# Expert stages: the first weight tile and three activation tiles of each stage left unsplit, their products in full fp32

## The chip, the cores and the metric

One Trainium2 chip, a program on 8 cores, each of which takes one batch entry of 256 tokens by 256 features through the same eight blocks with the same weights. The time is the device time of the slowest core in microseconds (us).

## The reference

Eight residual blocks follow one another. Four of them are mixtures of experts, of two forms, each run twice; these are what the change touches:

```python
def _L0_ffn_ref(h, router_w, w_gate, w_up, w_down, sh_gate, sh_up, sh_down, sh_gate_w):
    E, K = (16, 4); I_MOE, I_SH = (176, 704)
    probs = softmax(h @ router_w.T)
    top_vals, top_idx = top_k(probs, K); top_vals = top_vals / top_vals.sum(-1)
    comb = zeros((N, E)).at[arange(N)[:, None], top_idx].add(top_vals)
    y = einsum('eni,eih->enh', silu(h @ w_gate) * (h @ w_up), w_down)
    routed = einsum('enh,ne->nh', y, comb)
    shared = silu(h @ sh_gate) * (h @ sh_up) @ sh_down
    return routed + sigmoid(h @ sh_gate_w) * shared

def _L1_ffn_ref(x, gate_w, w1, w2, w3, sw1, sw2, sw3):   # 8 experts, top 2, no gate on the shared part
    ...

x = x + attention_a0(ln(x)); x = x + L0_ffn(ln(x)); x = x + retention(ln(x)); x = x + L0_ffn(ln(x))
x = x + attention_a1(ln(x)); x = x + L1_ffn(ln(x)); x = x + state_space(ln(x)); x = x + L1_ffn(ln(x))
```

All inputs and the output are fp32.

## The kernel before

**Stages.** `program` runs eight blocks one after the other. Blocks 2 and 4 are `ffn_block` with T = 28 tiles (SHARED = 6 of them of the shared expert, gated), blocks 6 and 8 the same function with T = 14 (SHARED = 3). A tile is 128 hidden units: of the gate and up matrices 4 blocks of 128 x 128 each side (2 x KC, KC = 2), and of the down matrix 128 x 256. Its weights are 768 columns, 384 KB.

**Split products.** A product in near-full precision is made of three in the format fp32r: each operand is split into a rounded part (high) and a rest (low). `pe_three` (L208 to L210) issues high x high, low x high, high x low on TensorE. For the weights, ScalarE rounds a tile (`high`, L755, to `w_h`) and GpSimd subtracts (`low`, helper L215, to `w_l`). For the hidden tile, ScalarE rounds it (`high_hidden`, L767) and VectorE subtracts (`low_hidden`, L841). For the stage's input x, the same happens once (`x_h`, `x_l`).

**Buffers.** Raw weights lie in a ring of RING = 6 slots; the first six tiles of a stage are loaded by the stage before (`Loads.start`, L99, a burst of one-tile DMAs followed by the one-hot table). The synchronous engine's queue (SP) reloads a slot (L673): tile t waits for `w_low` of tile t - 6, the moment when the raw tile has been rounded and subtracted. Split weights have SPLITS = 7 slots, PSUM banks for gate/up are 4, hidden slots 4.

**Order on the engines**, written out by hand:

- TensorE: transposes of x, logits, a wait for `x_low`, `gate_up` of tiles 0 to 3, then for each t: `gate_up(t + 4)`, in the routed part `broadcast(t + 2)` (the routing share of tile t + 2 spread over the partitions, L699), `project(t)` (hidden times down matrix, accumulated in `out`). `gate_up(t)` waits for `w_low` of t and for the PSUM bank of tile t - 4; `project(t)` for `hidden_low` of t.
- ScalarE: `high(0)`, copies of x, `high(1)`, `high(2)`, the router's exp, `high(3)`, `high(4)`, then silu, `high(5)` and hidden roundings in between; in the loop over t: `high_hidden(t + 1)` (from t = 1), `high(t + 6)`, `silu(t + 4)`.
- GpSimd: `low(t)` for t = 0 to T - 1.
- VectorE: the router's top-k; `activate` (silu(gate) x up), `low_hidden(t + 1)`, `weigh(t + 2)` (times the share, L836), `activate(t + 4)`.

Each engine goes through its list in order, so a wait holds up all that stands behind it.

Of the kernel before, what the change touches and what calls it, by code (L numbers as in the profile page):

```python
# [608 lines left out]
def ffn_block(nc, sh, loads, following, table_next, root_eps, tag, weights, experts, top, n_tiles, shared, gated):  # L609
# [9 lines left out]
    BANKS, RING, SPLITS = 4, FFN_RING, 7  # L619
    HIDDEN = 4  # L620
    pad = max(8 - top, 4)
    assert 3 * E <= P
# [10 lines left out]
    with ExitStack() as ctx:  # L633
# [5 lines left out]
        act_g = sb("act_g", [P, BANKS, S])  # L639
        hidden_h, hidden_l = sb("hidden_h", [P, HIDDEN, S], F32R), sb("hidden_l", [P, HIDDEN, S], F32R)  # L640
        logit = sb("logit", [P, CT, R])
        top1, inv, gate = sb("top1", [P, CT]), sb("inv", [P, CT]), sb("gate", [P, CT])
# [15 lines left out]
        block = sh.block  # L658

        def wait_freed(eng, t):  # L660

            if t < SHARED:
                eng.wait_ge(hidden_low, t + 1)
            else:
                eng.wait_ge(act_done, t - SHARED + 1)

        @block.sync
        def _(sp):
            sh.wait_normed(sp)
            sh.clear_old(sp)  # L670
            for t in range(RING, T):
                sp.wait_ge(w_low, t - RING + 1)
                sp.dma_start(w[:, t % RING, :], weights[t]).then_inc(w_in[t][0], 16)  # L673
            following.start(sp)
            if not following.first:
                rows = sh.dram["out"].rearrange("(j p) d -> p j d", p=P)
                for j in range(CT):
                    sp.wait_ge(x_final, j + 1)
                    sp.dma_start(rows[:, j, :], sh.x[:, j, :]).then_inc(sh.out_done, 16)

        @block.tensor
        def _(pe):
            def gate_up(t):
                i, slot = t % BANKS, t % SPLITS
                pe.wait_ge(w_low, t + 1)
                if t >= BANKS:
                    wait_freed(pe, t - BANKS)
                for a in range(2):
                    for kc in range(KC):
                        cols = slice((a * KC + kc) * P, (a * KC + kc + 1) * P)  # L690
                        last = pe_three(nc, gu[i][:, a, :], (w_h[:, slot, cols], x_h[:, kc, :]),
                                        (w_l[:, slot, cols], x_l[:, kc, :]), kc == 0, kc == KC - 1)
                last.then_inc(gu_done, 1)

            def broadcast(t):
                k = t - SHARED
                if k >= 2:
                    pe.wait_ge(hidden_low, t - 1)
                nc.tensor.matmul(bcast[k % 2][:, 0:S], onehot[:, k * P:(k + 1) * P], shares[:, :],  # L699
                                 start=True, stop=True).then_inc(bcast_done, 1)  # L700

            def project(t):
                pe.wait_ge(hidden_low, t + 1)
                if gated and t == SHARED:
                    pe.wait_ge(shared_added, CT)
                starts, ends = (0, SHARED) if gated else (), (SHARED - 1, T - 1) if gated else (T - 1,)
                for j in range(CT):
                    cols = slice(j * P, (j + 1) * P)
                    last = pe_three(nc, out[j][:, :], (hidden_h[:, t % HIDDEN, cols], w_h[:, t % SPLITS, GU:GU + D]),
                                    (hidden_l[:, t % HIDDEN, cols], w_l[:, t % SPLITS, GU:GU + D]),  # L710
                                    t in starts, t in ends, skip_group_check=True)
                    if t == T - 1 and j == 0:
# [37 lines left out]
        def _(act):  # L750
# [18 lines left out]
            act.wait_ge(sh.var_ready, sh.norms)  # L769
            high(0)  # L770
            act.wait_ge(xT_banked, 1)
# [3 lines left out]
            nc.scalar.activation(x_h[:, 1, :], gu[1][:, 0, :], ACT.Copy).then_inc(x_high, 1)  # L775
            high(1)
            high(2)
            act.wait_ge(shifted, 1)
            nc.scalar.activation(exps[:, :, :], logit[:, :, :], ACT.Exp).then_inc(exps_done, 1)
            high(3)  # L780
            high(4)
            silu(0)
            high(5)
            silu(1)
            high_hidden(0)
            silu(2)
            high_hidden(1)
            silu(3)
            for t in range(T):
                if t and t + 1 < T:  # L790
                    high_hidden(t + 1)
# [10 lines left out]
        def _(pool):  # L802
# [3 lines left out]
            def low(t):  # L806
                slot = t % SPLITS
                pool.wait_ge(w_high, t + 1)
                pool_low(nc, w[:, t % RING, :], w_h[:, slot, :], w_l[:, slot, :]).then_inc(w_low, 1)

            for t in range(T):
                low(t)
            if following.first:
# [3 lines left out]
        def _(dve):  # L817
# [6 lines left out]
            def activate(t):  # L824
                dve.wait_ge(silu_done, t + 1)
                if t < SHARED:
                    nc.vector.tensor_tensor(hidden(t), act_g[:, t % BANKS, :], gu[t % BANKS][:, 1, :],
                                            ALU.mult).then_inc(hidden_done, 1)
# [4 lines left out]
            def weigh(t):  # L833
                dve.wait_ge(bcast_done, t - SHARED + 1)
                dve.wait_ge(act_done, t - SHARED + 1)
                nc.vector.tensor_tensor(hidden(t), act_g[:, t % BANKS, :], bcast[(t - SHARED) % 2][:, 0:S],  # L836
                                        ALU.mult).then_inc(hidden_done, 1)

            def low_hidden(t):
                dve.wait_ge(hidden_high, t + 1)  # L840
                nc.vector.tensor_tensor(hidden_l[:, t % HIDDEN, :], hidden(t), hidden_h[:, t % HIDDEN, :].bitcast(F32),  # L841
# [49 lines left out]
            activate(1)  # L891
            low_hidden(0)
            activate(2)
            split_share()
            activate(3)
            for t in range(T):
                if t + 1 < T:
                    low_hidden(t + 1)
# [1567 lines left out]
```

## Time and profile before

| | us |
|---|---|
| median of 3 runs | 728.19 (727.99 to 728.58) |
| profiled execution, its own time | 726.51 |
| its span, slowest core (core 3) | 724.7 |
| spans of the 8 cores | 717.4 to 724.7 |
| expert stages, about | 101 to 169, 221 to 289, 443 to 481, 684 to 722 |

The spans run from the first to the last instruction of a core; all times in rows are from the span's start on core 3. "PE" is TensorE with its products, "PEld" its weight loads, DVE is VectorE, ACT ScalarE, POOL GpSimd, SP the synchronous engine. A bracket at the end of a timeline row gives the idle time before it and who ended it. PEclk is the clock granted to TensorE as a share of full speed: 1.00 is 2.4 GHz, 0.50 is 1.2 GHz.

### The profile page before, as it was taken

To read this page: it belongs to the slowest core of one execution; us is meant where nothing else is said; L and a number is where in the kernel's file an instruction comes from. 1 tells how busy PE (TensorE), PEld (TensorE's weight loads), DVE (VectorE), ACT (ScalarE), POOL (GpSimd) and SP (SyncE) were. 2 spreads that over 40 slices of the span, in tenths; PEclk is the share of its full clock that TensorE was granted. 3 is DMA by queue.
4 is the path that set the end of the run, shared out by engine and by line. 5 is a ranking of instruction groups with operands and counts; after the bars stand their busy time and mean duration, and the time that the engine had idled before them with its cause. 6 is when DMAs were issued, how large, how long until landed. Compare 5 with 4: busy or idle time off the path is not lost. (4 is left out here: it accounts for less than half of the span.)

```text
span 724.7 us, 13020 instructions; the slowest of 8 cores (717.4 to 724.7 us)
## 1 busy us (share of the span) xinstructions
PE 665.0 (92%) x4448; PEld 576.9 (80%) x4448; DVE 513.4 (71%) x1029; ACT 470.4 (65%) x1150; POOL 428.9 (59%) x324
## 2 busy tenths in 40 slices
PE   5899999998899999889999998996799999999898
PEld 4788869996568998589888976964688788788687
DVE  3787755555725555578888874457899999999544
ACT  3655456663227665546666546649999999999263
POOL 3444246754217663656676536810799899899483
PEclk9999999999999999989999999998799999999999
DMA  8334016681305567012222502804423333322050
GB/s 244 133 118 168 2 47 194 196 259 40 134 1 153 172 163 252 2 34 77 73 74 75 187 2 76 232 12 174 140 92 105 105 94 105 105 96 72 12 164 16
DMA packets 30868, 79.72 MB, mean 110 GB/s; under 512 B 4449, under 2 KB 5729, under 8 KB 30450
## 3 DMA queue, kind: packets, MB, share of 16 engines
q1 hardware_dynamic: 30802, 78.88, 34.9%
q8 instruction: 36, 0.59, 0.3%
q14 instruction: 30, 0.25, 0.1%
HBM read 78.47 MB, written 0.39 MB: 109 GB/s over the span
## 5 line engine op out<-in xcount | busy, mean ns | idle before, releaser
L2170 POOL TENSOR_TENSOR ss_hc<-ss_state,ss_crow 128x1024 f32<-128x1024 f32 x63 | 147.3, 2367 | 44.7 <-DMA ss_crow<-ss_c_rows 25.7
L215 POOL TENSOR_TENSOR f_w_l<-ffn_inputs,f_w_h 128x768 fp32r<-128x768 f32 x84 | 137.2, 1650 | 42.3 <-ACT f_w_h L755 42.3
L2255 DVE TENSOR_TENSOR_SCAN ss_state<-ss_decay,ss_dbu 128x1024 f32<-128x1024 f32 x64 | 141.8, 2268 | 2.0 <-ACT ss_decay L2121 1.9
L2034 PE MATMUL ss_y<-ss_hc,ident 128*128 128x256 f32 x512 | 120.0, 385 | 6.0 <-POOL ss_hc L2170 6.0
L2034 PEld LDWEIGHTS ss_y<-ss_hc,ident 128*128 128x128 f32 x512 | 95.5, 193 | 18.4 <-POOL ss_hc L2170 6.9
L2121 ACT ACTIVATE ss_decay<-ss_dt,ss_a_neg 128x256 f32<-128x256 f32 x256 | 106.3, 492 | 0.3 <-DVE ss_state L2255 0.3
L208 PE MATMUL f_gu<-f_x_h,f_w_h 128*128 128x256 f32 x336 | 97.4, 290 | 3.0 <-POOL f_w_l L215 2.1
L209 PE MATMUL f_gu<-f_x_l,f_w_h 128*128 128x256 f32 x336 | 95.0, 283 | 0.0
L210 PE MATMUL f_gu<-f_x_h,f_w_l 128*128 128x256 f32 x336 | 94.8, 282 | 0.0
L215 POOL TENSOR_TENSOR a_w_l<-attn_inputs,a_w_h 128x512 fp32r<-128x512 f32 x48 | 67.1, 1413 | 21.1 <-ACT a_w_h L1606 14.5
L755 ACT ACTIVATE f_w_h<-ffn_inputs 128x768 fp32r<-128x768 f32 x84 | 70.0, 843 | 1.2
L208 PEld LDWEIGHTS f_gu<-f_x_h,f_w_h 128*128 128x128 f32 x336 | 64.1, 191 | 5.9 <-POOL f_w_l L215 5.8
L2137 ACT ACTIVATE ss_scaled_u<-ss_uT,ss_bT 128x256 f32<-128x256 f32 x160 | 67.6, 492 | 0.0
L209 PEld LDWEIGHTS f_gu<-f_x_l,f_w_h 128*128 128x128 f32 x336 | 64.4, 192 | 0.0
L210 PEld LDWEIGHTS f_gu<-f_x_h,f_w_l 128*128 128x128 f32 x336 | 64.3, 191 | 0.0
L836 DVE TENSOR_TENSOR f_bcast<-f_act_g,f_bcast 128x256 f32<-128x256 f32 x66 | 28.2, 427 | 50.6 <-PE f_bcast L699 50.6
L761 ACT ACTIVATE f_act_g<-f_gu 128x256 f32<-128x256 f32 x84 | 32.3, 385 | 42.4 <-PE f_gu L210 42.3
L208 PE MATMUL f_out<-f_w_h,f_hidden_h 128*128 128x256 f32 x168 | 53.3, 317 | 2.2 <-DVE f_hidden_l L841 1.8
L2009 PE MATMUL ss_dbu<-ident,ss_scaled_u 128*128 128x128 f32 x320 | 42.9, 278 | 9.5 <-DVE ss_state L2255 9.1
L2009 PEld LDWEIGHTS ss_dbu<-ident,ss_scaled_u 128*128 128x128 f32 x320 | 36.2, 143 | 17.2 <-issue 12.6
L210 PE MATMUL f_out<-f_w_h,f_hidden_l 128*128 128x256 f32 x168 | 47.3, 282 | 0.0
L209 PE MATMUL f_out<-f_w_l,f_hidden_h 128*128 128x256 f32 x168 | 47.3, 282 | 0.0
(402 smaller groups left out, 1655.4 us busy)
## 6 DMA issues: line engine op xcount, KB each, us to landing
ffn_inputs<-in_f_w SPq DMA_DIRECT2D x84, 384.0 KB, 4.0
ss_crow<-ss_c_rows SPq DMA_DIRECT2D x64, 256.0 KB, 3.1
attn_inputs<-in_a_w SPq DMA_DIRECT2D x16, 640.0 KB, 4.5
attn_inputs<-in_a_w SPq DMA_DIRECT2D x16, 512.0 KB, 5.4
ffn_inputs<-in_f_hot SPq DMA_DIRECT2D x2, 704.0 KB, 10.6
attn_inputs<-in_rt_wqkvg SPq DMA_DIRECT2D x1, 1024.0 KB
attn_inputs<-in_rt_decay SPq DMA_DIRECT2D x1, 1024.0 KB, 10.8
attn_inputs<-in_rt_w_gate SPq DMA_DIRECT2D x1, 768.0 KB, 11.9
```

What stands on the lines that cost most here:

```text
L208: nc.tensor.matmul(bank, highs[0], highs[1], start=start, stop=False, **kw)
L209: nc.tensor.matmul(bank, highs[0], lows[1], start=False, stop=False, **kw)
L210: return nc.tensor.matmul(bank, lows[0], highs[1], start=False, stop=stop, **kw)
L215: return nc.gpsimd.tensor_tensor(low, value, high.bitcast(F32), ALU.subtract)
L755: nc.scalar.activation(w_h[:, t % SPLITS, :], w[:, t % RING, :], ACT.Copy).then_inc(w_high, 1)
L761: nc.scalar.activation(act_g[:, t % BANKS, :], gu[t % BANKS][:, 0, :], ACT.Silu).then_inc(silu_done, 1)
L2009: last = nc.tensor.transpose(dbu[k % SLOTS][:, i, kc, half * P:(half + 1) * P], scaled_u[:, turns(k) % 2, i, half, kc * P:(kc + 1) * P], s ...
L2034: last = nc.tensor.matmul(y[:, m, :], sh.ident[:, :], hc[:, k % DEEP, i, m, :], start=k == 0 and i == 0 and m == 0, stop=k == PAIRS - 1 an ...
L2121: last = nc.scalar.activation(decay[:, k % DEEP, i, m, :], dt[:, m, :], ACT.Exp, scale=a_neg[:, m, 2 * k + i:2 * k + i + 1])
L2137: last = nc.scalar.activation(scaled_u[:, turns(k) % 2, i, half, :], uT[:, half, :], ACT.Copy, scale=bT[:, half, 2 * k + i:2 * k + i + 1])
L2170: nc.gpsimd.tensor_tensor(hc[:, i, 0:n, :, :], state[:, i, 0:n, :, :], crow[:, k % CROWS, 0:n, :].rearrange("p (i a) t -> p i a t", a=1).b ...
L2255: nc.vector.tensor_tensor_scan(state[:, i, :, :, :].rearrange("p i k t -> p (i k t)"), decay[:, i, :, :, :].rearrange("p i k t -> p (i k t)"),
```

## The change

In every expert stage: tile 0's weights are not split; its gate and up products take the raw weights and the unrounded x (`sh.xT`) in one full fp32 product each. The hidden tiles 0, T - 2 and T - 1 are not split either: VectorE writes them to a new fp32 buffer `hidden_w` in SBUF, and their projections take that and the raw down matrix in the ring slot. The roundings and subtractions of these go away, the others keep their order and move up. `project(t)`, the banks' release and the broadcasts wait for `hidden_done` where the tile is whole; GpSimd's and ScalarE's counts leave tile 0 out. The reload of tile 0's slot (with tile 6) waits for `down_done` of tile 0. The weights of tiles T - 2 and T - 1 are still split for their gate and up products.

```diff
--- before.py
+++ after.py
@@ -618,6 +618,7 @@
     AHEAD = 4
     BANKS, RING, SPLITS = 4, FFN_RING, 7
     HIDDEN = 4
+    WHOLE_IN, WHOLE_HIDDEN = (0,), (0, T - 2, T - 1)
     pad = max(8 - top, 4)
     assert 3 * E <= P
     s = lambda name: sh.sem(f"{tag}_{name}")
@@ -638,6 +639,7 @@
         x_h, x_l = sb("x_h", [P, KC, S], F32R), sb("x_l", [P, KC, S], F32R)
         act_g = sb("act_g", [P, BANKS, S])
         hidden_h, hidden_l = sb("hidden_h", [P, HIDDEN, S], F32R), sb("hidden_l", [P, HIDDEN, S], F32R)
+        hidden_w = sb("hidden_w", [P, len(WHOLE_HIDDEN), S])
         logit = sb("logit", [P, CT, R])
         top1, inv, gate = sb("top1", [P, CT]), sb("inv", [P, CT]), sb("gate", [P, CT])
         probs, best = sb("probs", [P, CT, E + pad]), sb("best", [P, CT, 8])
@@ -657,10 +659,29 @@
 
         block = sh.block
 
+        def whole(t):
+
+            return hidden_w[:, WHOLE_HIDDEN.index(t), :]
+
+        def split_weights(t):
+
+            return t + 1 - sum(u <= t for u in WHOLE_IN)
+
+        def split_hiddens(t):
+
+            return t + 1 - sum(u <= t for u in WHOLE_HIDDEN)
+
+        def wait_hidden(eng, t):
+
+            if t in WHOLE_HIDDEN:
+                eng.wait_ge(hidden_done, t + 1)
+            else:
+                eng.wait_ge(hidden_low, split_hiddens(t))
+
         def wait_freed(eng, t):
 
             if t < SHARED:
-                eng.wait_ge(hidden_low, t + 1)
+                wait_hidden(eng, t)
             else:
                 eng.wait_ge(act_done, t - SHARED + 1)
 
@@ -669,7 +690,10 @@
             sh.wait_normed(sp)
             sh.clear_old(sp)
             for t in range(RING, T):
-                sp.wait_ge(w_low, t - RING + 1)
+                if t - RING in WHOLE_IN:
+                    sp.wait_ge(down_done, t - RING + 1)
+                else:
+                    sp.wait_ge(w_low, split_weights(t - RING))
                 sp.dma_start(w[:, t % RING, :], weights[t]).then_inc(w_in[t][0], 16)
             following.start(sp)
             if not following.first:
@@ -682,12 +706,19 @@
         def _(pe):
             def gate_up(t):
                 i, slot = t % BANKS, t % SPLITS
-                pe.wait_ge(w_low, t + 1)
+                if t in WHOLE_IN:
+                    pe.wait_ge(*w_in[t])
+                else:
+                    pe.wait_ge(w_low, split_weights(t))
                 if t >= BANKS:
                     wait_freed(pe, t - BANKS)
                 for a in range(2):
                     for kc in range(KC):
                         cols = slice((a * KC + kc) * P, (a * KC + kc + 1) * P)
+                        if t in WHOLE_IN:
+                            last = nc.tensor.matmul(gu[i][:, a, :], w[:, t % RING, cols], sh.xT[:, kc, :],
+                                                    start=kc == 0, stop=kc == KC - 1)
+                            continue
                         last = pe_three(nc, gu[i][:, a, :], (w_h[:, slot, cols], x_h[:, kc, :]),
                                         (w_l[:, slot, cols], x_l[:, kc, :]), kc == 0, kc == KC - 1)
                 last.then_inc(gu_done, 1)
@@ -695,20 +726,24 @@
             def broadcast(t):
                 k = t - SHARED
                 if k >= 2:
-                    pe.wait_ge(hidden_low, t - 1)
+                    wait_hidden(pe, t - 2)
                 nc.tensor.matmul(bcast[k % 2][:, 0:S], onehot[:, k * P:(k + 1) * P], shares[:, :],
                                  start=True, stop=True).then_inc(bcast_done, 1)
 
             def project(t):
-                pe.wait_ge(hidden_low, t + 1)
+                wait_hidden(pe, t)
                 if gated and t == SHARED:
                     pe.wait_ge(shared_added, CT)
                 starts, ends = (0, SHARED) if gated else (), (SHARED - 1, T - 1) if gated else (T - 1,)
                 for j in range(CT):
                     cols = slice(j * P, (j + 1) * P)
-                    last = pe_three(nc, out[j][:, :], (hidden_h[:, t % HIDDEN, cols], w_h[:, t % SPLITS, GU:GU + D]),
-                                    (hidden_l[:, t % HIDDEN, cols], w_l[:, t % SPLITS, GU:GU + D]),
-                                    t in starts, t in ends, skip_group_check=True)
+                    if t in WHOLE_HIDDEN:
+                        last = nc.tensor.matmul(out[j][:, :], whole(t)[:, cols], w[:, t % RING, GU:GU + D],
+                                                start=t in starts, stop=t in ends, skip_group_check=True)
+                    else:
+                        last = pe_three(nc, out[j][:, :], (hidden_h[:, t % HIDDEN, cols], w_h[:, t % SPLITS, GU:GU + D]),
+                                        (hidden_l[:, t % HIDDEN, cols], w_l[:, t % SPLITS, GU:GU + D]),
+                                        t in starts, t in ends, skip_group_check=True)
                     if t == T - 1 and j == 0:
                         last.then_inc(half_done, 1)
                 last.then_inc(down_done, 1)
@@ -767,27 +802,25 @@
                 nc.scalar.activation(hidden_h[:, t % HIDDEN, :], hidden(t), ACT.Copy).then_inc(hidden_high, 1)
 
             act.wait_ge(sh.var_ready, sh.norms)
-            high(0)
+            high(1)
             act.wait_ge(xT_banked, 1)
             nc.scalar.activation(sh.xT[:, 0, :], gu[0][:, 0, :], ACT.Copy).then_inc(xT_even, 1)
             nc.scalar.activation(x_h[:, 0, :], gu[0][:, 0, :], ACT.Copy).then_inc(x_high, 1)
             act.wait_ge(xT_odd, 1)
             nc.scalar.activation(x_h[:, 1, :], gu[1][:, 0, :], ACT.Copy).then_inc(x_high, 1)
-            high(1)
             high(2)
+            high(3)
             act.wait_ge(shifted, 1)
             nc.scalar.activation(exps[:, :, :], logit[:, :, :], ACT.Exp).then_inc(exps_done, 1)
-            high(3)
             high(4)
             silu(0)
             high(5)
             silu(1)
-            high_hidden(0)
             silu(2)
             high_hidden(1)
             silu(3)
             for t in range(T):
-                if t and t + 1 < T:
+                if t and t + 1 < T and t + 1 not in WHOLE_HIDDEN:
                     high_hidden(t + 1)
                 if t + 6 < T:
                     high(t + 6)
@@ -805,11 +838,12 @@
 
             def low(t):
                 slot = t % SPLITS
-                pool.wait_ge(w_high, t + 1)
+                pool.wait_ge(w_high, split_weights(t))
                 pool_low(nc, w[:, t % RING, :], w_h[:, slot, :], w_l[:, slot, :]).then_inc(w_low, 1)
 
             for t in range(T):
-                low(t)
+                if t not in WHOLE_IN:
+                    low(t)
             if following.first:
                 pool_rstd(nc, sh, pool, 1 if root_eps is None else 2)
 
@@ -824,7 +858,7 @@
             def activate(t):
                 dve.wait_ge(silu_done, t + 1)
                 if t < SHARED:
-                    nc.vector.tensor_tensor(hidden(t), act_g[:, t % BANKS, :], gu[t % BANKS][:, 1, :],
+                    nc.vector.tensor_tensor(whole(t) if t in WHOLE_HIDDEN else hidden(t), act_g[:, t % BANKS, :], gu[t % BANKS][:, 1, :],
                                             ALU.mult).then_inc(hidden_done, 1)
                 else:
                     nc.vector.tensor_tensor(act_g[:, t % BANKS, :], act_g[:, t % BANKS, :], gu[t % BANKS][:, 1, :],
@@ -833,11 +867,11 @@
             def weigh(t):
                 dve.wait_ge(bcast_done, t - SHARED + 1)
                 dve.wait_ge(act_done, t - SHARED + 1)
-                nc.vector.tensor_tensor(hidden(t), act_g[:, t % BANKS, :], bcast[(t - SHARED) % 2][:, 0:S],
+                nc.vector.tensor_tensor(whole(t) if t in WHOLE_HIDDEN else hidden(t), act_g[:, t % BANKS, :], bcast[(t - SHARED) % 2][:, 0:S],
                                         ALU.mult).then_inc(hidden_done, 1)
 
             def low_hidden(t):
-                dve.wait_ge(hidden_high, t + 1)
+                dve.wait_ge(hidden_high, split_hiddens(t))
                 nc.vector.tensor_tensor(hidden_l[:, t % HIDDEN, :], hidden(t), hidden_h[:, t % HIDDEN, :].bitcast(F32),
                                         ALU.subtract).then_inc(hidden_low, 1)
 
@@ -889,12 +923,11 @@
             activate(0)
             take_share()
             activate(1)
-            low_hidden(0)
             activate(2)
             split_share()
             activate(3)
             for t in range(T):
-                if t + 1 < T:
+                if t + 1 < T and t + 1 not in WHOLE_HIDDEN:
                     low_hidden(t + 1)
                 if t >= SHARED - 1 and t + 2 < T:
                     weigh(t + 2)
```

## Rows read from the trace of the kernel before

**Rows 1.** The page, part 1: busy time of each engine, share of the span, instructions.

```profile
PE 665.0 (92%) x4448; PEld 576.9 (80%) x4448; DVE 513.4 (71%) x1029; ACT 470.4 (65%) x1150; POOL 428.9 (59%) x324
```

**Rows 2.** Windows: length, busy us of each engine (instructions), granted clock, DMA share, GB/s.

```profile
101.00:169.00 68.00, 66.49 (x541) 64.11 (x542) 36.63 (x113) 43.60 (x88) 43.06 (x28) 1.00 0.61 186
...
684.50:722.50 38.00, 35.75 (x281) 33.46 (x279) 19.69 (x64) 22.01 (x46) 25.37 (x14) 1.00 0.29 84
```

**Rows 3.** Timeline of TensorE, head of the first expert stage: start, length, line, instruction.

```profile
103.14 0.36 PE L208 MATMUL f_gu<-f_x_h,f_w_h 128*128 128x256 f32 x1
...
104.98 0.39 PE L208 MATMUL f_gu<-f_x_h,f_w_h 128*128 128x256 f32 x1 [0.17 <-POOL f_w_l L215]
...
114.08 0.28 PE L210 MATMUL f_out<-f_w_h,f_hidden_l 128*128 128x256 f32 x1
114.20 0.28 PE L208 MATMUL f_gu<-f_x_h,f_w_h 128*128 128x256 f32 x1
```

**Rows 4.** Timeline of GpSimd, same stretch: the rests of the weight tiles.

```profile
101.00 1.60 POOL L215 TENSOR_TENSOR f_w_l<-ffn_inputs,f_w_h 128x768 fp32r<-128x768 f32 x1 [0.31 <-ACT f_w_h L755]
103.38 9.10 POOL L215 TENSOR_TENSOR f_w_l<-ffn_inputs,f_w_h 128x768 fp32r<-128x768 f32 x6 [0.79 <-ACT f_w_h L755]
```

**Rows 5.** Timeline of ScalarE, same stretch: the rounding of the weight tiles.

```profile
102.47 1.57 ACT L755 ACTIVATE f_w_h<-ffn_inputs 128x768 fp32r<-128x768 f32 x2
...
104.11 1.57 ACT L755 ACTIVATE f_w_h<-ffn_inputs 128x768 fp32r<-128x768 f32 x2
...
110.01 0.84 ACT L755 ACTIVATE f_w_h<-ffn_inputs 128x768 fp32r<-128x768 f32 x1
```

**Rows 6.** One line of the kernel: L673, reloads of the ring, and their time to landing.

```profile
DMA to landing us min/median/max: 2.9/3.6/6.0
```

**Rows 7.** DMA issues, first weight tile of the burst that starts near 487 us.

```profile
ffn_inputs<-in_f_w SPq DMA_DIRECT2D x1, 384.0 KB, 3.5
```

**Rows 8.** DMA issues, first weight tile of the burst that starts near 398 us.

```profile
ffn_inputs<-in_f_w SPq DMA_DIRECT2D x1, 384.0 KB, 5.8
```

**Rows 9.** Timeline of TensorE, head of the last expert stage.

```profile
684.83 1.03 PE L719 MATMUL f_out<-x,ident 128*128 128x256 f32 x4
...
686.51 0.37 PE L208 MATMUL f_gu<-f_x_h,f_w_h 128*128 128x256 f32 x1
...
698.52 0.36 PE L208 MATMUL f_gu<-f_x_h,f_w_h 128*128 128x256 f32 x1
```

**Rows 10.** Timeline of GpSimd, head of the last expert stage.

```profile
684.35 1.81 POOL L215 TENSOR_TENSOR f_w_l<-ffn_inputs,f_w_h 128x768 fp32r<-128x768 f32 x1 [0.41 <-ACT f_w_h L755]
686.68 12.71 POOL L215 TENSOR_TENSOR f_w_l<-ffn_inputs,f_w_h 128x768 fp32r<-128x768 f32 x7 [0.52 <-ACT f_w_h L755]
```

**Rows 11.** Timelines of TensorE and VectorE, end of the last expert stage.

```profile
718.57 0.36 PE L208 MATMUL f_out<-f_w_h,f_hidden_h 128*128 128x256 f32 x1
...
720.95 0.38 PE L208 MATMUL f_out<-f_w_h,f_hidden_h 128*128 128x256 f32 x1 [0.24 <-DVE f_hidden_l L841]
...
721.65 0.28 PE L210 MATMUL f_out<-f_w_h,f_hidden_l 128*128 128x256 f32 x1
...
719.60 0.42 DVE L836 TENSOR_TENSOR f_bcast<-f_act_g,f_bcast 128x256 f32<-128x256 f32 x1
720.47 0.42 DVE L841 TENSOR_TENSOR f_hidden_l<-f_bcast,f_hidden_h 128x256 fp32r<-128x256 f32 x1 [0.45 <-ACT f_hidden_h L767]
```

**Rows 12.** Windows where the granted clock falls and comes back.

```profile
174.00:176.00 2.00, 1.31 (x8) 1.31 (x9) 0.64 (x2) 0.87 (x2) 2.00 (x3) 0.84 0.02 4
176.00:178.00 2.00, 2.00 (x12) 2.00 (x11) 0.24 (x1) 0.60 (x1) 2.00 (x6) 0.50 0.27 2
178.00:180.00 2.00, 2.00 (x16) 2.00 (x16) 1.93 (x6) 0.60 (x1) 2.00 (x5) 0.80 0.87 222
```

**Rows 13.** Timeline of TensorE at the granted clock of 0.50.

```profile
315.07 0.41 PE L209 MATMUL a_qk_bank<-a_x_l,a_w_h 128*128 128x256 f32 x1
315.29 0.41 PE L210 MATMUL a_qk_bank<-a_x_h,a_w_l 128*128 128x256 f32 x1
```


## Prediction

> **What bounds the kernel now.** I read the page first, for the engines' shares: TensorE is busy for 92% of the span, no other engine for more than 71% [rows 1]. Then the windows of the four expert stages, the only places that the change touches: in the first TensorE is busy for 66.49 of 68 us, in the last for 35.75 of 38, at the full granted clock, GpSimd for 43.06 and 25.37 [rows 2]; the second and the third look like their twins. So inside these stages TensorE sets the pace. Then the timelines. One product of 256 columns starts 0.12 us after the one before it [rows 3]; a gate/up tile is 12 of them (1.44 us), a projection 6 (0.72 us). Only the head waits for something else: GpSimd takes 1.60 us for the first rest, then 9.10/6 = 1.52 us each [rows 4], more than 1.44, and TensorE starts tile 1 at 104.98, released by a rest, though tile 0's 12 products from 103.14 end their turn at 104.58 [rows 3]. At the end the last projection waits for the chain weigh, round, subtract (VectorE at 719.60, VectorE again at 720.47, TensorE at 720.95) [rows 11].
>
> **The whole products.** A product of two full fp32 operands does not occur in these stages except as the residual through the identity: two products of 256 columns appear there as four instructions in 1.03 us, the last ending 0.38 us after its start like other single ones, so the distance is (1.03 - 0.38)/3 = 0.217 us [rows 9] and one product costs 0.43 us against 3 x 0.12 = 0.36. Ends for it: 0.36 (what it replaces) to 0.51 (two instructions of the 0.25 us that 1.03/4 would give); I take 0.43. Tile 0's four products: 1.74 us instead of 1.44. A whole projection: 0.87 instead of 0.72.
>
> **Head of the first stage, computed on the old time axis.** ScalarE no longer rounds tile 0, so tile 1 takes its early place, and GpSimd's rests all move up by one: rest 1 ends at 101.00 + 1.60 = 102.60; tile 2's rounding is the first half of the pair that began at 102.47 [rows 5], so rest 2 runs from 103.35 to 104.87, and rests 3, 4, 5 end at 106.4, 107.9, 109.4. TensorE: tile 0 from 103.14 to 104.88, tiles 1 to 4 without a wait to 106.32, 107.76, 109.20, 110.64, projection 0 to 111.51, tile 5 to 112.95, projection 1 to 113.67. Before, tile 6 began at 114.20 [rows 3]. Up to here the change gains 0.53 us.
>
> **The wait that it adds.** The raw tile 0 now stays in its ring slot until projection 0 has read it, so the synchronous queue's load of tile 6 waits for that projection, not for rest 0. It used to be issued at 102.6, when rest 0 ended, and to land some 3 us later. Now: projection 0's last instruction starts at 111.29 and ends 0.38 later, issue at 111.7. Behind it in the same queue stand the loads of tiles 7 to 11, whose own waits are long satisfied: they follow as a burst. A reload takes 2.9 to 6.0 us, median 3.6 [rows 6]; the first tile of a burst behind one small load took 3.5 [rows 7], of another, with attention weights still under way, 5.8 [rows 8]. The queue has nothing outstanding at 111.7, so I take 3.5, with 2.9 and 5.8 as ends: landed at 115.2. Tile 6's rounding, which ran at 110.01 [rows 5], waits for it, and with it everything behind it on ScalarE: silu of tile 4, the rounding of hidden tile 2, of tile 7. Then 0.84 us rounding, 0.07 handover, 1.52 us rest: tile 6 is ready at about 117.7. TensorE, which needs it at 113.67, idles 4.0 us and starts it 3.5 us later than before. Nothing gives that back: after it tile 7's rest is ready 1.55 us later, inside the 2.16 us of tile 6 and projection 2, the burst has brought tiles 8 to 11, and from there TensorE is the bound as before. The same holds in stage two: **+3.5 us each**.
>
> **Head of the last stage.** GpSimd is slower here, 1.81 us each [rows 10], and TensorE waited more. New sequence: tile 0 from 686.51 [rows 9] to 688.25, tile 1 to 689.69, tile 2 to 691.13 (its rest ends at 688.5), tiles 3 and 4 to 692.57 and 694.01 (rests 690.3, 692.1), projection 0 to 694.88, issue of load 6 at 695.1, landed 698.6, rounded 699.45, rest 701.3. TensorE would be ready at 697.1, 1.4 us before the old 698.52 [rows 9]; it starts tile 6 at 701.35, **+2.8 us**, after 4.2 us of idleness. The later stall of this stage (tile 8's rest behind a hidden rounding) hangs on the same tile 6 and moves along. Third stage alike.
>
> **Tail.** The last two hidden tiles need no rounding on ScalarE and no subtraction on VectorE. On the old axis: projection T-3 from 718.57 takes 0.8 us to 719.37; the weighing for T-2 is then done, that for T-1 at about 719.3 (it no longer queues behind a subtraction). Two whole projections of 0.87 end their turns at 721.1; before, the last product started at 721.65 and gave its turn at 721.77 [rows 11]. **-0.65 us per stage**, after 0.3 us of extra product time is paid. The wait in front of the next tile's broadcast is not reached by this.
>
> **The clock.** Where TensorE has had little to do (8 instructions in 2 us), its granted clock drops: 0.84, 0.50, 0.80 in three stretches of 2 us are (0.32 + 1.00 + 0.40) x 2 = 3.4 us at the lower level of 1.2 GHz, busy or not [rows 12]; the product distance there is 0.22 us instead of 0.12 [rows 13]. Four new idle stretches of 4 us can each call such a fall. One fall costs up to 3.4 x (1 - 0.12/0.22) = 1.5 us. Nothing in the trace shows a 4 us gap amid dense products, so the ends are no fall (0) and four (+6); the row that it is nearest to has a fall, but after longer thin work than 4 us; I take two on the core that ends last (+3), the middle. The Trainium skill, "TensorE: Matmul & The Clock Gate", part "The HAM clock gate", says that the array's default is the low clock and that only activity releases it; its table of goals advises against idle gaps between bursts of products, and so speaks against this change. By that rule alone all four gaps would be paid, which is the rival B below.
>
> **Sum.** 2 x (3.5 - 0.65) + 2 x (2.8 - 0.65) + 3.0 = 5.7 + 4.3 + 3.0 = +13.0 us. The profiled execution took 726.5 us (span 724.7) and would take 739.5; it lies 1.7 under the median of 728.19 of the runs shown, so I forecast 728.19 + 13.0 = **741.2 us**.
>
> **Rivals.**
> A: the stalls come, the clock never falls: 738.2. For it: in most of the trace short gaps leave the clock alone. 0.14.
> B: the clock falls in all four: +16.0, 744.2. For it: each gap is 4 us, and the core that ends last is the unluckiest of eight. 0.14.
> C: the burst of six loads shares the engines, and the first lands after 5.8 us [rows 8] instead of 3.5: four times 2.3 more, with two falls 750.4. Against it: the other burst [rows 7], whose first tile took 3.5 though `start` issues five tiles and the one-hot table right behind it. The Trainium skill, "DMA: Bandwidth & Descriptors", in its passage on HWDGE ordering, says that each engine takes descriptors in ring order, by which the first tile is not slowed by those behind it; the 3.5 agrees. 0.10.
> D: faster. The mechanism would be that load 6 is hidden anyway, so that only the removed rounding and rests count: heads -0.5 and -1.4, tails -0.65, in all 2 x (-1.15) + 2 x (-2.05) = -6.4, 721.8. It decides at the landing: load 6 must have landed 2.4 us (rounding and rest) before 114.20, by 111.8, which is the moment of its issue. The head would have to put projection 0 some 3 us earlier. 0.04.
> E: the two effects cancel (landing 2.9, falls none, and a head that gains more than computed): within 0.2%, 0.02.
> My forecast, stalls with one to three falls: 0.56.
>
> **Range and chances.** The low end takes A with landings of 2.9 us: 738.2 - 4 x 0.6 = 735.8. The high end takes B (744.2) with landings of about 4.5 us, 748.2. Outside lie D, E and most of C. Faster by over 0.2% (about what a measurement of this kernel can tell from no change) 0.04, within it 0.02, slower 0.94.
>
> **What would show it.** In the new profile: L673's successor has six loads back to back in each stage, the first issued right behind projection 0; ScalarE's rounding of tile 6 released by a DMA; TensorE idle for about 4 us before tile 6 in every expert stage, released by a rest on GpSimd; no wait at tiles 1 to 4; the last two projections as two products of 0.43 us each; the granted clock at 0.50 after some of the gaps. The forecast is wrong if tile 6 lands before TensorE asks for it, if the gap is under 2 us, or if a whole product costs much more than 0.43 us.

## The result and the profile after

The changed kernel takes **745.44 us** (median of four runs, 745.0 to 747.06), the kernel before on the same chip 728.38 (four runs, 727.99 to 730.35). The ratio is 1.0244, interval 1.0226 to 1.0262: some 17 us slower, where 13.0 were forecast. In the profiled execution core 4 ends last, after 743.2 us where the kernel before took 724.7. Of before all rows are from core 3, of after from core 4, so starts differ by up to a microsecond; distances are what is compared. In some executions of most kernels here, the kernel before included, cores of one die ran for long stretches at a granted clock of 0.81 and the time came out longer, so single times given below are of runs without such a stretch, stage lengths are read on cores without one, and some comparisons have a wide interval or none.

All cores are late, not one. The view of the cores of the kernel after, span and mean granted TensorE clock (before, the two dies had 721.6 and 721.8 us at 0.987 and 0.990):

```profile
core 4: 743.2 us, clock 0.975
...
die 0 (median of its cores): 739.9 us, clock 0.970
die 1 (median of its cores): 739.8 us, clock 0.975
```

The first part of the page says that less work takes longer, as in [rows 1]: 40 product instructions fewer, ScalarE 7.5 us and GpSimd 6.2 us less busy, while TensorE's busy time rose by 3.4 us. A product counts as busy for longer when its clock is low (0.41 us against 0.28 in the timeline below).

```profile
PE 668.4 (90%) x4408; PEld 581.9 (78%) x4408; DVE 509.2 (69%) x1017; ACT 462.9 (62%) x1134; POOL 422.7 (57%) x320
```

The timeline of TensorE at the head of the first expert stage, after the change (compare [rows 3]; L741 is the new whole projection, L719 here the whole gate/up products):

```profile
103.26 1.98 PE L719 MATMUL f_gu<-xT,ffn_inputs 128*128 128x256 f32 x8
...
110.81 1.03 PE L741 MATMUL f_out<-ffn_inputs,f_hidden_w 128*128 128x256 f32 x4
...
113.71 0.28 PE L210 MATMUL f_out<-f_w_h,f_hidden_l 128*128 128x256 f32 x1
119.21 0.58 PE L208 MATMUL f_gu<-f_x_h,f_w_h 128*128 128x256 f32 x1 [5.22 <-POOL f_w_l L215]
119.59 0.41 PE L209 MATMUL f_gu<-f_x_l,f_w_h 128*128 128x256 f32 x1
119.80 0.41 PE L210 MATMUL f_gu<-f_x_h,f_w_l 128*128 128x256 f32 x1
...
124.07 0.41 PE L209 MATMUL f_gu<-f_x_l,f_w_h 128*128 128x256 f32 x1
124.28 0.37 PE L210 MATMUL f_gu<-f_x_h,f_w_l 128*128 128x256 f32 x1
124.49 0.28 PE L208 MATMUL f_gu<-f_x_h,f_w_h 128*128 128x256 f32 x1
```

Four readings. Up to projection 1 the change gains (0.12 us is a product's turn, the time until the next one starts): 113.71 + 0.12 - 103.26 = 10.57 us from tile 0 to the end of that projection, where before it took 114.20 - 103.14 = 11.06 [rows 3]. Then TensorE stands idle for 5.22 us, and a rest from GpSimd releases it. The first product behind the gap takes 0.58 us instead of 0.28 to 0.39, and from there the starts lie 0.21 us apart instead of 0.12. That ends at 124.49, 5.3 us after the restart.

Who made TensorE wait? The timelines of the SP queue, ScalarE and GpSimd in the same stretch, and the first load's own line in the DMA issues, time to landing at its end:

```profile
111.87 10.64 SPq L697 DMA_DIRECT2D ffn_inputs<-in_f_w  x9
```

```profile
ffn_inputs<-in_f_w SPq DMA_DIRECT2D x1, 384.0 KB, 4.8
```

```profile
116.69 0.84 ACT L790 ACTIVATE f_w_h<-ffn_inputs 128x768 fp32r<-128x768 f32 x1 [6.73 <-DMA ffn_inputs<-in_f_w]
117.44 0.36 ACT L796 ACTIVATE f_act_g<-f_gu 128x256 f32<-128x256 f32 x1
```

```profile
117.61 4.56 POOL L215 TENSOR_TENSOR f_w_l<-ffn_inputs,f_w_h 128x768 fp32r<-128x768 f32 x3 [8.05 <-ACT f_w_h L790]
```

Read downwards it is one chain: projection 0 reads the raw slot until 110.81 + 1.03 = 111.84; the queue, which waited for it, issues tile 6's load at 111.87; it lands 4.8 us later; ScalarE rounds at 116.69, GpSimd takes the rest at 117.61, TensorE begins at 119.21. Silu of tile 4 queued behind the rounding (117.44); the row has the rest, and not silu, as what released TensorE. One line of the kernel seen as a whole, L697, says the same of the core's four stages: ScalarE waited for these loads four times, 23.9 us in all.

```profile
  ACT f_w_h L790: 23.9, 4
...
DMA to landing us min/median/max: 3.0/4.5/9.2
```

The windows across the gap: length, busy us of PE, PEld, DVE, ACT, POOL, granted clock, DMA share, GB/s:

```profile
113.00:115.00 2.00, 0.98 (x9) 0.78 (x7) 0.00 (x0) 0.00 (x0) 0.00 (x0) 1.00 0.43 49
115.00:117.00 2.00, 0.00 (x0) 0.00 (x0) 0.00 (x0) 0.31 (x1) 0.00 (x0) 1.00 0.91 309
117.00:119.00 2.00, 0.00 (x0) 0.00 (x0) 0.76 (x2) 2.00 (x6) 1.39 (x1) 0.66 1.12 375
119.00:121.00 2.00, 1.79 (x8) 1.80 (x9) 0.76 (x2) 1.09 (x3) 2.00 (x3) 0.50 0.92 290
121.00:123.00 2.00, 2.00 (x12) 2.00 (x10) 0.41 (x2) 0.66 (x2) 1.16 (x1) 0.50 0.94 352
123.00:125.00 2.00, 2.00 (x13) 2.00 (x13) 0.34 (x2) 0.85 (x1) 0.57 (x1) 0.63 0.98 338
125.00:127.00 2.00, 2.00 (x20) 2.00 (x18) 0.76 (x2) 1.48 (x3) 0.98 (x1) 1.00 0.20 71
```

With nothing on TensorE the granted clock goes from 1.00 (2.4 GHz) to 0.50 (1.2 GHz) while the gap is still open, stays there with TensorE at full work, and comes back before 125. The low level lasted (0.68 + 1 + 1 + 0.74) x 2 = 6.8 us, twice the 3.4 of [rows 12].

The tail of the last stage, timelines of TensorE and VectorE (compare [rows 11]):

```profile
737.85 0.36 PE L208 MATMUL f_out<-f_w_h,f_hidden_h 128*128 128x256 f32 x1
...
738.65 1.89 PE L741 MATMUL f_out<-ffn_inputs,f_hidden_w 128*128 128x256 f32 x8
```

```profile
737.76 0.79 DVE L870 TENSOR_TENSOR f_hidden_w<-f_act_g,f_bcast 128x256 f32<-128x256 f32 x2
```

From the start of projection T-3 to the end of the last product's turn: 738.65 + 8 x 0.216 - 737.85 = 2.53 us, before 721.65 + 0.12 - 718.57 = 3.20 [rows 11]. The waits are gone; VectorE's two weighings run back to back.

**Where the time went, on all cores.** A stage's length is taken from its first gate/up product to the end of its last projection. Mean of the cores, in us, four stages and their sum (eight cores; for e4 and e6 each stage over the cores that ran it at a clock of 1.00, six or eight of them):

| kernel | stage 1 | 2 | 3 | 4 | sum |
|---|---|---|---|---|---|
| before | 65.7 | 65.7 | 35.4 | 35.4 | 202.3 |
| after | 71.0 | 71.3 | 39.2 | 39.2 | 220.7 |
| tail only (e1) | 65.05 | 65.05 | 34.75 | 34.75 | 199.6 |
| after, TensorE kept busy (e3) | 69.2 | 69.4 | 37.8 | 38.1 | 214.5 |
| after, reload no longer waits (e4) | 64.58 | 64.58 | 33.42 | 33.42 | 196.0 |
| the same, with a swap (e6) | 64.57 | 64.57 | 32.67 | 32.67 | 194.5 |

Outside these stages nothing moved: span less sum is 519.2 us before and after. The stages of the mean core grew by 18.4 us and the profiled execution's time by 18.5 (726.5 to 745.0). The medians of the runs differ by 17.1, since the profiled execution of before lies 1.9 under the median beside it, that of after 0.4.

### The profile page after: what moved, and what is told of

The parts are those of the page before. It is cut to its first block and busy times, and to the rows that moved or that the text cites. A ratio compares the mean times of both kernels' runs of the same rounds, so it can differ in the third digit from the quotient of the medians.

```text
span 743.2 us, 12900 instructions; the slowest of 8 cores (735.9 to 743.2 us)
## 1 busy us (share of the span) xinstructions
PE 668.4 (90%) x4408; PEld 581.9 (78%) x4408; DVE 509.2 (69%) x1017; ACT 462.9 (62%) x1134; POOL 422.7 (57%) x320
## 5 line engine op out<-in xcount | busy, mean ns | idle before, releaser
L215 POOL TENSOR_TENSOR f_w_l<-ffn_inputs,f_w_h 128x768 fp32r<-128x768 f32 x80 | 130.6, 1646 | 71.9 <-ACT f_w_h L790 71.9
L208 PE MATMUL f_gu<-f_x_h,f_w_h 128*128 128x256 f32 x320 | 95.7, 299 | 18.2 <-POOL f_w_l L215 18.2
L209 PE MATMUL f_gu<-f_x_l,f_w_h 128*128 128x256 f32 x320 | 93.3, 292 | 0.0
L210 PE MATMUL f_gu<-f_x_h,f_w_l 128*128 128x256 f32 x320 | 93.2, 291 | 0.0
L790 ACT ACTIVATE f_w_h<-ffn_inputs 128x768 fp32r<-128x768 f32 x80 | 67.1, 844 | 25.5 <-DMA ffn_inputs<-in_f_w 23.9
L870 DVE TENSOR_TENSOR f_bcast<-f_act_g,f_bcast 128x256 f32<-128x256 f32 x58 | 24.8, 428 | 53.7 <-PE f_bcast L730 53.7
L208 PE MATMUL f_out<-f_w_h,f_hidden_h 128*128 128x256 f32 x144 | 46.9, 325 | 0.4 <-DVE x L937 0.4
L864 DVE TENSOR_TENSOR f_act_g<-f_act_g,f_gu 128x256 f32<-128x256 f32 x66 | 27.4, 415 | 26.9 <-ACT f_act_g L796 26.9
L208 PE MATMUL a_qk_bank<-a_x_h,a_w_h 128*128 128x256 f32 x128 | 40.9, 320 | 3.4 <-POOL a_w_l L215 1.6
```

What stands on the lines that cost most here:

```text
L208: nc.tensor.matmul(bank, highs[0], highs[1], start=start, stop=False, **kw)
L209: nc.tensor.matmul(bank, highs[0], lows[1], start=False, stop=False, **kw)
L210: return nc.tensor.matmul(bank, lows[0], highs[1], start=False, stop=stop, **kw)
L215: return nc.gpsimd.tensor_tensor(low, value, high.bitcast(F32), ALU.subtract)
L790: nc.scalar.activation(w_h[:, t % SPLITS, :], w[:, t % RING, :], ACT.Copy).then_inc(w_high, 1)
```

## The experiments

### The parts alone

**e1_tail_only** keeps the whole products of the last two hidden tiles alone; tile 0 is split as before, in the old order of ScalarE.

```diff
-    WHOLE_IN, WHOLE_HIDDEN = (0,), (0, T - 2, T - 1)
+    WHOLE_IN, WHOLE_HIDDEN = (), (T - 2, T - 1)
...
-            high(1)
+            high(0)
...
+            high(1)
...
```

> Only the last two hidden tiles of each expert stage stay whole; tile 0 is split as before and its slot is reloaded as before. My theory (the lost time is the late reload of tile 0's slot and the clock falls behind it; the whole products themselves cost little and the shorter tail gains): 4 x -0.65 = -2.6 us against the kernel before, about 725.8, no new idle stretch at the head. Rival (full fp32 products are what costs, far more than 0.43 us each): slower than before, by half of the 17 us or so, since half of the whole projections are here.

Ratio 0.9965 (0.9937 to 0.9992). Each stage is shorter by 0.66 to 0.68 us on all eight cores, 2.7 in all; no gap, and the clock stays at 1.00 in all four stages. So the tail is the gain it was reckoned to be, and the loss is in the other half of the change.

**e2_wait_only** is the kernel before with the added wait and nothing else: tile 0 is rounded as ever, but its slot's reload waits for projection 0.

```diff
-                sp.wait_ge(w_low, t - RING + 1)
+                sp.wait_ge(*((down_done, 1) if t == RING else (w_low, t - RING + 1)))
```

> The kernel before with one edit: the reload of tile 0's slot waits for the projection of tile 0. All products are split. My theory: the whole loss and none of the gains, 17.1 + 6.4 = +23.5 us, about 752; TensorE idle 4 to 6 us ahead of tile 6 in each of four stages. Rival (whole products cost): well under +17, since none is here.

Ratio 1.0358 (1.0325 to 1.0391), runs of 752.3 to 755.7. TensorE at tile 6 of the first stage, core 4:

```profile
119.57 0.58 PE L208 MATMUL f_gu<-f_x_h,f_w_h 128*128 128x256 f32 x1 [4.97 <-POOL f_w_l L215]
```

The wait alone makes the loss; the whole products are no part of it. With them absent it costs more (+26 us, where 23.5 were expected) than the change did, since the gains are missing.

### The reload freed from the projection

**e4_own_down** and, unchanged, **e7_own_down_again**. The change stays, but the down half of tile 0 comes once more by a small load into a buffer of its own, projection 0 reads that, and the slot's reload waits only for gate/up 0.

```diff
+            sp.dma_start(down0[:, :], weights[0][:, GU:GU + D]).then_inc(down0_in, 16)
...
                 if t - RING in WHOLE_IN:
-                    sp.wait_ge(down_done, t - RING + 1)
+                    sp.wait_ge(gu_done, t - RING + 1)
...
-                        last = nc.tensor.matmul(out[j][:, :], whole(t)[:, cols], w[:, t % RING, GU:GU + D],
+                        last = nc.tensor.matmul(out[j][:, :], whole(t)[:, cols],
+                                                down0[:, :] if t == 0 else w[:, t % RING, GU:GU + D],
```

> The changed kernel, with tile 0's down matrix loaded a second time into a buffer of its own, so that the slot is free, and reloaded, once tile 0's gate and up products are done (about 105 in the first stage instead of 111.7). My theory: no gap, no clock fall in the expert stages, heads -0.5 and -1.4, tails -0.65: -6.4 us against the kernel before, about 722. Rival (whole products cost): still slower than before, over 730.

> The own-buffer kernel once more, for its time beside an undisturbed kernel before: stages of 64.58, 64.58, 33.42 and 33.42 us, that is 6.3 us less than before's, a ratio of 0.991. Rival (full fp32 products cost): not below 1.

The timelines of SP, TensorE and ScalarE on core 4 of e4:

```profile
104.94 15.98 SPq L700 DMA_DIRECT2D ffn_inputs<-in_f_w  x11
```

```profile
113.39 0.28 PE L210 MATMUL f_out<-f_w_h,f_hidden_l 128*128 128x256 f32 x1
113.51 0.28 PE L208 MATMUL f_gu<-f_x_h,f_w_h 128*128 128x256 f32 x1
...
699.54 0.39 PE L208 MATMUL f_gu<-f_x_h,f_w_h 128*128 128x256 f32 x1 [0.49 <-POOL f_w_l L215]
```

```profile
109.53 0.84 ACT L796 ACTIVATE f_w_h<-ffn_inputs 128x768 fp32r<-128x768 f32 x1
```

The load of tile 6 is issued at 104.94, 7 us earlier than after the change, ScalarE rounds the tile at 109.53 without waiting, and TensorE goes from projection 1 to tile 6 at the distance of neighbours. The clock does not fall in these stages; the windows of core 4 over the first and the third stage:

```profile
103.00:168.00 65.00, 64.78 (x521) 62.85 (x521) 34.63 (x107) 40.35 (x81) 40.01 (x26) 1.00 0.68 194
442.00:478.00 36.00, 35.51 (x264) 32.70 (x264) 18.20 (x65) 21.27 (x44) 22.98 (x13) 1.00 0.61 162
```

The stages sum to 196.0 us: 6.3 less than before, 24.7 less than after. The ratio of e4 is 0.9982 (0.9931 to 1.0033), which settles nothing, as it rests on three runs and one of them took 733.0; the other two took 722.4 and 723.7 beside 726.4 to 730.7 of the kernel before, and one of e7 took 722.6 beside 728.5 to 728.9. The stage lengths are the same to 0.01 us in both. That the loss is gone is shown by the stages; the gain of the whole kernel has these three times for it and no interval.

**e6_own_down_swap** and **e9_swap_again** add one exchange on ScalarE, aimed at the one wait that e4 still shows, ahead of tile 8 in a short stage: the weights' rounding goes ahead of the hidden tile's at the last shared tile.

```diff
             for t in range(T):
+                if t == SHARED - 1:
+                    high(t + 6)
                 if t and t + 1 < T and t + 1 not in WHOLE_HIDDEN:
                     high_hidden(t + 1)
-                if t + 6 < T:
+                if t + 6 < T and t != SHARED - 1:
                     high(t + 6)
```

> The own-buffer kernel (tile 0's down matrix in its own buffer, early reload), and ScalarE rounds weight tile SHARED + 5 before, not behind, the first routed hidden tile. Theory (the 0.77 us step ahead of tile 8 in the two short stages comes from that rounding standing behind the hidden tile's): those two stages shrink from 33.42 to about 32.8 us each, the long ones stay at 64.58; 0.9963 times the own-buffer kernel's 0.9913, about 720.6 against 728.2. Rival (something else, the hidden tile itself, is late there): no change, 722.

> The own-buffer kernel with the two roundings swapped, once more for its time: stages of 64.57, 64.57, 32.67 and 32.67 us, 7.8 us less than before's in all, a ratio of 0.989 (720 against 728.2). Rival (full fp32 products cost): not below 1.

The short stages fall from 33.42 to 32.67, the long ones stay; 194.5 in all, 7.8 less than before. One run took 720.2 us beside 728.5 to 728.9; e9 brought no time to set beside it (its runs took 742.5 to 788.2), but the same stage lengths. By its stages this is the best version. There is no interval for its time.

### The clock taken from the stall

**e3_stay_busy** and, unchanged, **e8_stay_busy_again**: after's kernel, wait and all, with four spare products of 512 columns through the identity (eight instructions in the trace) on TensorE where the gap opens. Their result is not used. FILL is 4.

```diff
             for t in range(T):
+                if t == 2:
+                    pe.wait_ge(parts_ready, 1)
+                    pe_stay_busy(nc, sh, bcast[1][:, :], FILL)
                 if t + AHEAD < T:
                     gate_up(t + AHEAD)
```

> The changed kernel, with four spare products of 512 columns (0.86 us each, 3.4 us together) in the gap ahead of tile 6's gate and up products of each expert stage, after the wait for the routing parts. My theory with the clock as a term of its own: the gap and its length stay, the granted clock stays at 1.00 in the expert stages, and 2.3 us per stage come back, 9 in all: about 736. Rival (the stall alone makes the 17 us, the clock costs nothing since TensorE catches up): unchanged within 1 us of 745.4.

> The stay-busy kernel once more, for its time: stage lengths 12 us above those before (mean of the cores) and 6 below the changed kernel's, so about 740, a ratio of 1.016. Rival (the clock costs nothing): 745.

Core 3 of e3, timeline of TensorE, then the windows over the same gap:

```profile
113.27 0.28 PE L210 MATMUL f_out<-f_w_h,f_hidden_l 128*128 128x256 f32 x1
113.39 3.59 PE L242 MATMUL f_bcast<-ident 128*128 128x512 f32 x8
117.38 0.39 PE L208 MATMUL f_gu<-f_x_h,f_w_h 128*128 128x256 f32 x1 [0.40 <-POOL f_w_l L215]
117.60 0.28 PE L209 MATMUL f_gu<-f_x_l,f_w_h 128*128 128x256 f32 x1
```

```profile
115.00:117.00 2.00, 1.98 (x5) 0.57 (x3) 0.76 (x2) 1.25 (x3) 1.22 (x1) 1.00 0.84 238
117.00:119.00 2.00, 1.62 (x13) 1.62 (x14) 0.76 (x2) 1.91 (x4) 1.31 (x2) 1.00 1.07 246
```

TensorE gets the real work no earlier (the two useful products around the gap start 117.38 - 113.27 = 4.11 us apart; 4.67 on average of 32 gaps, 4.53 after), but the clock stays at 1.00. Of 32 gaps one was followed by a fall in e3 and three in e8, against 32 of 32 after. The stages sum to 214.5 and 214.9 us. The ratios are 1.0205 (1.0151 to 1.026) and 1.0115 (1.0011 to 1.0219), runs of 739.9 to 742.6 and 737.6 to 741.9, all below the 745.0 to 747.1 of after. (The second ratio counts a run of the kernel before of 738.3; beside the three others, 728.5 to 728.9, it is about 1.016.) The expectation had 736 for e3: 6 us came back and not 9. So the stall without the clock costs 214.5 - 196.0 = 18.5 us, and the clock 220.7 - 214.5 = 6.2.

The split depends a little on how it is made. The gaps of after, 4.53 us from start to start, hold 4.41 beyond a product's turn, four times 17.6; that would leave 7.1 for the clock. The gaps of e3 were 0.14 us longer each, 0.6 in all, which explains most of the difference. I give both ends.

**e10_wait_longer** lengthens the stall instead: the reload waits for projection 1.

```diff
-                    sp.wait_ge(down_done, t - RING + 1)
+                    sp.wait_ge(down_done, t - RING + 2)
```

> The changed kernel, where the reload of tile 0's slot waits for the second projection instead of the first, 2.16 us of TensorE work later (tile 5's 12 products and projection 1's 6). My theory (the reload's issue time sets the restart): each gap ahead of tile 6 grows by about 2.2 us, to 6 to 7 us, each expert stage by 2.2 and a little more for a longer time at the low clock, 9 to 12 us in all: 754 to 757. Rival (the gap is set by something else, such as the rests' backlog on GpSimd): under 2 us more in all.

Core 0 of e10, timeline of TensorE:

```profile
110.75 0.28 PE L210 MATMUL f_out<-f_w_h,f_hidden_l 128*128 128x256 f32 x1
116.94 0.58 PE L208 MATMUL f_gu<-f_x_h,f_w_h 128*128 128x256 f32 x1 [5.92 <-POOL f_w_l L215]
```

The gap grows by 2.15 us to a mean of 6.68, the sum of the stages by 8.8, four times 2.2; one run took 755.8. The time that TensorE spends at the low clock behind the restart stays 4.7 us on average (4.6 after). So the stall is paid by its length, one for one, and the clock once per gap: a gap two microseconds longer cost no more of it.

### The landing

**e5_one_load_first** asks whether the five loads issued behind tile 6's slow it down: the second waits until the first has landed.

```diff
                     sp.wait_ge(w_low, split_weights(t - RING))
+                if t == RING + 1:
+                    sp.wait_ge(*w_in[RING])
                 sp.dma_start(w[:, t % RING, :], weights[t]).then_inc(w_in[t][0], 16)
```

> The changed kernel, where the reload with tile 7 is issued only once tile 6 has landed, so that tile 6 travels alone. Theory that the five loads behind it slow the first one: its mean time to landing over the four stages and eight cores falls from 3.7 us (changed kernel) to the 3.2 us of the kernel before. Rival (the first load's time does not depend on those behind it): it stays at 3.7. The total is no test, since tile 7 then comes 3 us later and TensorE waits a second time ahead of it: about equal to the changed kernel or up to 6 us slower.

The first load of a stage landed after 3.42 us on average (2.84 to 4.79), where it took 3.69 after (2.91 to 5.13) and 3.17 before (2.86 to 3.58), each over 32 loads. That lies between what the two theories wanted. The gaps shrank from 4.53 to 4.26 us, by as much as the landing, and the sum of the stages stayed 220.7; one run took 746.6. The mean hides that the cores differ. In e5 cores 0 and 5 waited 4.14 us on average for the first load and the other six 3.2, as in the kernel before; after the change, cores 0, 2, 4 and 6 waited 4.02 and the odd ones 3.36, and it is the even ones that end last (741.8 to 743.2 us against 735.9 to 738.1). **Inconclusive:** the followers may have a share of 0.3 us in the landing; with them held back two cores still have long ones, and what makes these stays open.

## Why the prediction was right, and where it was off

By terms, predicted and measured (mean over cores, four stages together, us):

| term | predicted | measured | from |
|---|---|---|---|
| heads, own gain | -3.9 | -3.6 | e1 less e4 |
| tails | -2.6 | -2.7 | e1 |
| stall for tile 6 | +16.5 | +18.5 (17.6) | e3 less e4 (gaps of after) |
| clock | +3.0 | +6.2 (7.1) | after less e3 |
| sum | +13.0 | +18.4 | stages after less before |

**The whole products** cost what was read from the residual [rows 9]: L741's four take 1.03 us, (1.03 - 0.38)/3 = 0.217 us apart, and the tail's eight (1.89 - 0.38)/7 = 0.216. **The heads** gained 0.47 and 1.33 us where 0.53 and 1.4 were forecast; there was no wait at tiles 1 to 4. **The tails** gained 0.67 us each against 0.65.

**The added wait** came out as described, step by step: the issue right behind projection 0 (111.87 against 111.7), the burst behind it, ScalarE's rounding released by a DMA, TensorE released by a rest. e2 shows that the wait alone does it and e4 that without it the loss is gone, and the landing at 116.7 excludes rival D, in which the load would be hidden. The sizes were low: in "nothing outstanding at 111.7, so I take 3.5" the landing was 3.69 on average, up to 5.1, and 4.8 in the first stage of the core that ended last. That is the first mis-sized term, +16.5 against 17.6 to 18.5, of which 4 x 0.19 = 0.8 us is the landing by itself. Rival C, a landing of 5.8 every time, did not come. That the loads behind the first do not slow it, which the prediction set against C, is left unsettled by e5 (3.42 with them held back, 3.69 with them).

**The clock** is the second and larger one. "I take two on the core that ends last" was the middle between ends that the trace before could not separate, and the middle was wrong: there was a fall behind every gap, 4 of 4 on each of the eight cores. On the falls rival B was right, at 0.14. The prediction had each stretch too short as well: the low level lasted 3.4 us in 13 of the 32 stages and 6.8 in 19, where one stretch of 3.4 [rows 12] had been assumed. Of the 5.4 us on average some 0.8 lay in the idle gap, where they cost nothing; TensorE worked through the other 4.63 (3.1 to 6.2), at 0.21 us per product instead of 0.12, which is 4.63 x (1 - 0.12/0.213) = 2.0 us per gap, 8.1 in all. Measured were 6.2 to 7.1. Part of the difference is likely that the slower products cover a wait that would come otherwise: the 0.5 us ahead of tile 8 in a short stage (e4 at 699.54) is missing in every short stage of after in which the low clock lasted 6.8 us, and 0.4 to 0.5 of it stands in three of the seven where it lasted 3.4. That is at most 0.5 in each of two short stages, 1.0 us of the 1.0 to 1.9; that it is the cause is argued, not shown. So the 1.5 us assumed for a fall came near the 1.5 to 1.8 measured partly by luck: a longer stretch, and some of its cost hidden. The Trainium skill, "TensorE: Matmul & The Clock Gate", part "The HAM clock gate", has it that the low clock is the default and activity what lifts it, and its goals advise against gaps between bursts. These traces agree: 32 of 32 gaps after, 1 of 32 with spare products in them. By that rule alone the forecast would have been B's 744.2 us.

The forecast of 741.2 us was right in sign and mechanism and 4 us low, with 745.4 inside its range; the stages grew by 18.4, and the two mis-sized terms come to 2.0 + 3.2 = 5.2 of the 5.4 us missing there. The medians lie only 17.1 us apart, which brings the forecast nearer to its mark than its terms were.

## What to carry to other kernels

Leaving an operand whole saves the engines' preparation but holds its buffer until the last reader is done; before making such a change, find who waits for the slot, and put the reload's landing plus the preparation behind the new moment of release. If that comes after TensorE asks for the tile, copy the late-read part into a small buffer of its own (e4), which kept the gain, 6.3 us in stage lengths, and lost all of the stall. And price a new gap of TensorE in the middle of dense products as the gap plus its clock, once per gap: here some 4.5 us and 1.5 to 1.8 more.

## What the runs showed of the hardware

- Gaps of 3.6 us and more from start to start between dense products were followed by a fall of TensorE's granted clock to 0.50, from 1.00 and twice from 0.81, in 127 of 128 cases (after, e2, e5, e10; the exception was one gap of 3.92 us in e5). It came back after 3.4, 6.8 or, in six stages, 10.2 us, with TensorE fully at work for much of it. Four spare products of 512 columns (eight instructions) in the gap left 4 falls in 64 (e3, e8).
- The gaps of 4.5 and of 6.7 us left about the same low time behind the restart, 4.6 and 4.7 us.
- One load of 384 KB at the head of a burst of six landed after 3.7 us on average, 3.2 when the loads came one by one, with a spread of 2.9 to 5.1 against 2.9 to 3.6. The long landings sat on some of the cores, and which ones differed between executions.
